# Low halves of the mixes and the final addition from GpSimd to VectorE, with three queues reordered

### What is the reference?

```python
# attention-like block, n = 8192 tokens, 16 heads of 32
x_shift = jnp.roll(x, shift=1, axis=1)
def mix(m, W, bias):
    return (m * x + (1.0 - m) * x_shift) @ W.T + bias
g, r, k, v = mix(mg, Wg..), mix(mr, Wr..), mix(mk, Wk..), mix(mv, Wv..)
kv = k * v
acc = decay * acc + kvt            # a scan along the tokens
wkv = accs + u * kv
ln = layernorm of r * wkv per head
out = (sigmoid(g) * ln) @ Wo.T + Wo_b
...
# feed-forward block: routing over 64 tiles in 8 clusters
cluster_idx = argmax(calibrate(xf @ cluster_sigs.T))
tile_idx = cluster_idx * 8 + argmax(calibrate(tile scores of that cluster))
comp = tanh(gelu(xf @ compress_w1 + b1) @ compress_w2 + b2)
mag = small spline of comp, with the weights of tile_idx
y = layernorm(xf + mag * directions[tile_idx] * output_scale) * gamma + beta
...
x = x + layernorm(attention(layernorm(x)))
x = x + layernorm(ffn(layernorm(x)))
```

### What was edited?

- `finish` (the last addition, x1 + xf) goes from GpSimd to VectorE, and so do the low parts of V, K and GATE; VectorE already had the low part of R. GpSimd keeps the reciprocal roots and the shifts.
- On VectorE the order changes: both residual additions come before `delta` and the mixes of the next step; the low parts of V sit between the mixes of V and K, those of K are taken at the start of the next pass; the heads' `normalise` of chunks 0 and 1 comes before `affine`; `receive` 1 and 2 come after the first residual addition.
- On TensorE the centering of chunks 2 and 3 moves ahead of the compression matmuls and of V 1; the turning of the one-hot rows, the table matmuls and the two first direction matmuls each move one projection chunk earlier or later as the diff shows.
- On ScalarE the squares of heads 2 and 3 move ahead of the values, and the high parts of V behind the two `normalise_first`.

```diff
@@ gpsimd
-            def finish(s, p):
-                for g in (2 * p, 2 * p + 1):
-                    pool.wait_ge(zn_done, G * s.n + g + 1)
-                    pool.tensor_tensor(x1[s.u][:, g, :], x1[s.u][:, g, :], xf[:, g, :],
-                                       ALU.add).then_inc(fin_done, 1)
...
-                if do_proj:
-                    low_part(s, GATE, 0)
-                    low_part(s, GATE, 1)
...
-                    finish(e, 0)
...
-                    finish(e, 1)
...
-                    low_part(a, V, 0)
...
-                    low_part(a, V, 1)
-                    low_part(a, K, 0)
-                    low_part(a, K, 1)
@@ scalar
+                if do_norm:
+                    square_heads(h, 2)
+                    square_heads(h, 3)
                 if do_proj:
                     values(s, 0)
...
-                    square_heads(h, 2)
-                    square_heads(h, 3)
...
                 if do_norm:
                     squares_out(h, 2)
-                if do_mix:
-                    high_part(a, V, 0)
-                if do_norm:
                     squares_first(h, 0)
                     squares_out(h, 3)
                     close_squares("b", h, 1)
-                if do_mix:
-                    high_part(a, V, 1)
...
                     turned_rows(h, 0)
                     normalise_first(h, 1, e if do_end else None)
+                if do_mix:
+                    high_part(a, V, 0)
+                    high_part(a, V, 1)
@@ tensor
                     project(s, V, 0)
+                if do_norm:
+                    center_chunk(h, 2)
+                    center_chunk(h, 3)
                 if do_end:
                     (compression matmuls)
-                if do_proj:
-                    project(s, V, 1)
-                if do_norm:
-                    center_chunk(h, 2)
-                    center_chunk(h, 3)
                 for p in range(2):
                     if do_proj and do_norm:
-                        project(s, V, 2 + p, h, (2 * p, 2 * p + 1))
+                        project(s, V, 1 + p, h, (2 * p, 2 * p + 1))
...
                     (one-hot rows turned)
-                    project(s, K, 0)
+                    project(s, V, 3)
                     (table matmuls)
-                    project(s, K, 1)
+                    project(s, K, 0)
                     directions_group(e, 0)
                     directions_group(e, 1)
+                    project(s, K, 1)
@@ vector
+            def finish(s, p):
+                for g in (2 * p, 2 * p + 1):
+                    dve.wait_ge(zn_done, G * s.n + g + 1)
+                    dve.tensor_tensor(x1[s.u][:, g, :], x1[s.u][:, g, :], xf[:, g, :],
+                                       ALU.add).then_inc(fin_done, 1)
...
                 if do_end:
                     tile_scores(e)
+                if do_norm:
+                    gate_centered(h, 0)
+                    gate_centered(h, 1)
+                if do_proj and s.least >= 1:
+                    low_part(s, K, 0)
+                    low_part(s, K, 1)
...
                     normalise(h, 0)
                     normalise(h, 1)
                 if do_proj:
-                    decayed_sum(s, 1)
-                if do_end:
-                    directed(e, 1)
+                    low_part(s, GATE, 0)
+                    low_part(s, GATE, 1)
+                if do_end:
+                    affine(e, 0)
                 if do_norm:
                     normalise(h, 2)
                     normalise(h, 3)
+                if do_end:
+                    directed(e, 1)
...
                 if do_proj:
-                    decayed_sum(s, 3)
+                    decayed_sum(s, 1)
+                if do_end:
+                    finish(e, 0)
+                if do_proj:
+                    decayed_sum(s, 2)
...
+                if do_norm:
+                    residual(h, 0)
+                if do_proj:
                     receive(s, 1)
                     receive(s, 2)
+                    decayed_sum(s, 3)
                     receive(s, 3)
...
+                if do_end:
+                    finish(e, 1)
+                if do_norm:
+                    residual(h, 1)
                 if do_mix:
                     delta(a)
                     for c in range(C):
                         mix_chunk(a, V, c)
-                if do_norm:
-                    residual(h, 0)
-                if do_mix:
-                    mix_chunk(a, K, 0)
-                    mix_chunk(a, K, 1)
-                if do_norm:
-                    residual(h, 1)
-                if do_mix:
-                    mix_chunk(a, K, 2)
-                    mix_chunk(a, K, 3)
+                    low_part(a, V, 0)
+                    low_part(a, V, 1)
+                    for c in range(C):
+                        mix_chunk(a, K, c)
```

More of the change, by code:

```diff
@@ L724, in body @@
                     values(s, 2)
+                if do_end:
+                    act.wait_ge(ohT_ps, e.n + 1)
+                    if e.least >= 1:
+                        act.wait_ge(dirs_ps, G * e.n)
+                    act.activation(ohT[:], turn_ps[0][:], ACT.Copy).then_inc(ohT_done, 1)
                 if do_mix:
@@ L731, in body @@
                 if do_end:
[L733 to L736, removed]
-                if do_proj:
-                    high_part(s, R, 1)
-                if do_end:
                     act.wait_ge(tables_ps, e.n + 1)
@@ L745, in body @@
                                    ACT.Copy).then_inc(tS_done, 1)
+                if do_proj:
+                    high_part(s, R, 1)
                 if do_mix:
@@ L1027, in body @@
                     last.then_inc(comp_ps, 1)
-                if do_proj:
-                    project(s, V, 1)
-                if do_norm:
-                    center_chunk(h, 2)
-                    center_chunk(h, 3)
                 for p in range(2):
                     if do_proj and do_norm:
-                        project(s, V, 2 + p, h, (2 * p, 2 * p + 1))
+                        project(s, V, 1 + p, h, (2 * p, 2 * p + 1))
                     elif do_proj:
-                        project(s, V, 2 + p)
+                        project(s, V, 1 + p)
                     elif do_norm:
@@ L1416, in body @@
                     tile_scores(e)
+                if do_norm:
[4 more added lines that the diff above has]
+                    low_part(s, K, 1)
                 for k in range(CURVE_LINKS):
-                    if do_norm and k in (0, 4, 7, 11):
-                        gate_centered(h, {0: 0, 4: 1, 7: 2, 11: 3}[k])
+                    if do_norm and k in (5, 9):
+                        gate_centered(h, {5: 2, 9: 3}[k])
                     if do_end:
@@ L1424, in body @@
                 if do_proj:
-                    for c in range(3):
+                    for c in range(C):
                         mix_chunk(s, R, c)
@@ L1428, in body @@
                     head_variance(h)
[L1429 to L1432, removed]
                 if do_end:
@@ L1435, in body @@
                 if do_proj:
-                    mix_chunk(s, GATE, 0)
-                    mix_chunk(s, GATE, 1)
+                    low_part(s, R, 0)
+                    low_part(s, R, 1)
                 if do_end:
@@ L1441, in body @@
                     key_times_value(s, 0)
+                    mix_chunk(s, GATE, 0)
+                    mix_chunk(s, GATE, 1)
                     key_times_value(s, 1)
-                    mix_chunk(s, GATE, 2)
                 if do_norm:
@@ L1451, in body @@
                     key_times_value(s, 3)
+                    mix_chunk(s, GATE, 2)
                     mix_chunk(s, GATE, 3)
-                if do_end:
-                    affine(e, 0)
                 if do_norm:
@@ L1458, in body @@
                 if do_proj:
-                    decayed_sum(s, 1)
+                    low_part(s, GATE, 0)
[3 more added lines that the diff above has]
+                if do_norm:
+                    normalise(h, 2)
+                    normalise(h, 3)
                 if do_end:
@@ L1462, in body @@
                 if do_norm:
-                    normalise(h, 2)
-                    normalise(h, 3)
                     low_heads(h, 0)
@@ L1468, in body @@
                     receive(s, 0)
-                    decayed_sum(s, 2)
                 if do_norm:
@@ L1475, in body @@
                 if do_proj:
-                    decayed_sum(s, 3)
+                    decayed_sum(s, 1)
+                if do_end:
+                    finish(e, 0)
+                if do_proj:
+                    decayed_sum(s, 2)
+                if s.least == 0:
+                    split_out()
+                if do_norm:
+                    residual(h, 0)
+                if do_proj:
                     receive(s, 1)
                     receive(s, 2)
+                    decayed_sum(s, 3)
                     receive(s, 3)
```

(6 more changed lines are left out.)

### What did one profiled run look like?

One profiled execution on the slowest core, in us unless ns is written; L12 is line 12 of the kernel. 1 busy time (PEld: TensorE's weight loads), 2 busy tenths in 40 slices (PEclk: granted clock), 3 DMA queues, 4 the chain that ended last, 5 costly groups with the idle time before them and its releaser, 6 DMA issues.

```text
span 3148.4 us, 40610 instructions
## 1 busy us (share of the span) xinstructions
PE 2803.8 (89%) x12356; PEld 2200.2 (70%) x12356; DVE 2195.6 (70%) x3809; ACT 1831.1 (58%) x3735; POOL 1308.7 (42%) x812
## 2 busy tenths in 40 slices
PE   6799889989889898889898899898898988898984
PEld 5577677767677777677676777676777776776763
DVE  6676777766778666777667777667786667776664
ACT  5465655556565556565556555565655565655444
POOL 2344354443453443444443544434534434444432
PEclk9899889898899898899898898988998988998986
DMA  7333333333343333342333333333433333423310
GB/s 260 127 120 121 121 134 132 110 120 108 121 145 108 119 121 111 129 142 98 121 120 121 133 131 110 120 108 121 145 107 120 121 111 129 144 96 121 107 67 27
DMA packets 93642, 380.11 MB, mean 121 GB/s; under 512 B 7058, under 2 KB 7698, under 8 KB 60948
## 3 DMA queue, kind: packets, MB, share of 16 engines
q1 hardware_dynamic: 93460, 378.41, 35.1%
HBM read 336.44 MB, written 41.94 MB: 120 GB/s over the span
## 4 chain that ended last, share of the span: by engine, by line
PE 27%; DVE 25%; issue 22%; POOL 19%; ACT 6%; DMA 0%; DVEq 0%; POOLq 0%; ACTq 0%; SPq 0%
POOL head_rs L493 11%; DVE raw_mix L1221 8%; POOL mix_lo L480 5%; PE proj_ps L955 4%; PE proj_ps L956 4%; PE proj_ps L957 4%; PE head_ps L1131 4%; DVE acc L1243 4%; PE turn_ps L1135 3%; ACT junk L580 3%; DVE xf L1406 2%; PE head_ps L978 2%; DVE xf L1410 2%; DVE tg L1268 2%; PE turn_ps L915 2%
## 5 line engine op out<-in xcount | busy, mean ns | idle before, releaser
L955 PE MATMUL proj_ps<-mix_hi,w_slot 128*128 128x512 f32 x2048 | 882.8, 431 | 11.0 <-POOL mix_lo L480 10.3
L956 PE MATMUL proj_ps<-mix_lo,w_slot 128*128 128x512 f32 x2048 | 822.7, 402 | 0.0
L957 PE MATMUL proj_ps<-mix_hi,w_slot 128*128 128x512 f32 x2048 | 816.2, 399 | 0.0
L1221 DVE SCALAR_TENSOR_TENSOR raw_mix<-dx,vec,xnT 128x512 f32<-128x512 f32 x512 | 482.2, 983 | 318.0 <-POOL mix_lo L480 313.3
L493 POOL TENSOR_TENSOR head_rs<-head_ve,mhalf 128x64 f32<-128x64 f32 x32 | 351.3, 10979 | 808.0 <-DVE head_ve L1272 808.0
L480 POOL TENSOR_TENSOR mix_lo<-raw_mix,mix_hi 128x1024 fp32r<-128x1024 f32 x192 | 456.5, 2385 | 209.1 <-ACT mix_hi L605 209.1
L955 PEld LDWEIGHTS proj_ps<-mix_hi,w_slot 128*128 128x128 f32 x2048 | 395.7, 193 | 103.8 <-issue 25.8
L957 PEld LDWEIGHTS proj_ps<-mix_hi,w_slot 128*128 128x128 f32 x2048 | 393.1, 192 | 95.6
L956 PEld LDWEIGHTS proj_ps<-mix_lo,w_slot 128*128 128x128 f32 x2048 | 395.5, 193 | 90.3 <-issue 15.1
L605 ACT ACTIVATE mix_hi<-raw_mix 128x1024 fp32r<-128x1024 f32 x256 | 266.1, 1052 | 141.0 <-DVE raw_mix L1221 134.5
L486 POOL TENSOR_TENSOR x<-x,xf 128x512 f32<-128x512 f32 x128 | 223.4, 1765 | 136.0 <-ACT xf L659 136.0
(11 more groups left out here) (184 smaller groups left out, 5161.2 us busy)
## 6 DMA issues: line engine op xcount, KB each, us to landing
w_slot<-w_stream SPq DMA_DIRECT2D x250, 1024.0 KB, 5.0
xa<-x SPq DMA_DIRECT2D x32, 1024.0 KB, 5.5
x<-x SPq DMA_DIRECT2D x32, 1024.0 KB, 5.3
out<-x SPq DMA_DIRECT2D x32, 1024.0 KB, 10.5
w_stream<-w_slot SPq DMA_DIRECT2D x2, 2048.0 KB, 9.5
w_plain<-w_proj SPq DMA_DIRECT2D x3, 1024.0 KB, 7.2
w_stream<-o_hi SPq DMA_DIRECT2D x2, 1024.0 KB, 4.5
w_stream<-o_lo SPq DMA_DIRECT2D x2, 1024.0 KB, 4.7
```

Source lines behind the costliest of these rows:

```text
L955: pe.matmul(proj_ps[m][:], weight[:, m, 0, cols], hi, start=(c == 0), stop=False)
L956: pe.matmul(proj_ps[m][:], weight[:, m, 0, cols], lo, start=False, stop=False)
L957: last = pe.matmul(proj_ps[m][:], weight[:, m, 1, cols], hi, start=False, stop=(c == C - 1))
L1221: dve.scalar_tensor_tensor(raw_mix[c // 2][:, c % 2, :], dx[:, c, :], vec[:, VEC_MV + q, c:c + 1], xnT[:, c, 0:T], ALU.mult, ALU.add).then ...
```

### How fast was the old version?

| what | value |
|---|---|
| time, median of 3 runs | 3154.09 us (3149.05 to 3154.86) |
| time of the profiled execution | 3150.17 us |
| span of the profiled execution | 3148.4 us |
| TensorE busy | 2803.8 us (89%) |
| VectorE busy | 2195.6 us (70%) |
| ScalarE busy | 1831.1 us (58%) |
| GpSimd busy | 1308.7 us (42%) |
| mean granted TensorE clock | 0.904 |
| chain that ended last | PE 27%, DVE 25%, issue 22%, POOL 19%, ACT 6% |
| VectorE busy in 1555 to 1565, 1565 to 1575, 1575 to 1585 us | 9.50, 9.96, 9.93 us of 10 each |
| TensorE busy in the same three stretches | 8.14, 7.85, 10.00 us of 10 each |
| two mixes (L1221) in a row, with GpSimd not in a wide operation | 1.42 us |
| one pass with gamma (L1410) where it was short / where it was long | 0.68 us / 2.84 us |

### Faster or slower?

Faster: a run takes 11.0% less time than it did.

| kernel | median | runs | ratio to before, 95% interval |
|---|---|---|---|
| before | 3151.57 us | 4 (3148.74 to 3154.86) | |
| after | 2804.68 us | 4 (2793.98 to 2813.55) | 0.8898 [0.8864, 0.8931] |

The profiled execution took 2813.55 us, its span is 2811.7 us.

A forecast was written before the change was run, and what follows sets the result against it. TensorE was taken to bound the kernel, held up by a queue through VectorE. Per step 3.5 + 2.5 + 1.5 less 2 us gives 5.5 us, times 31 is 170 us: 2985 us, 8 in 10 between 2890 and 3095.

The forecast's parts named there:

- the stop before the routing rows: TensorE's wait for the rows before the routing scores, 112.9 us in all; removing it was to save 3.5 us a step.
- the term for the clock: Scores and hidden layer, 16 us at a granted clock of 0.58; 2.5 us a step were to come back.
- the term for the stop before the heads are spread: TensorE's wait for the normalised heads, 117.5 us in all; moving affine behind two heads was to save 1.5 us a step.
- 2 us a step for new waits: Loss of 2 us a step: VectorE waits in order for ScalarE's high parts, GATE 1 behind a residual.
- The load of VectorE: Moved passes add 10.1 us a step, faster passes return 4.5 and 3.2; VectorE ends 2 us higher, about 72 of 90.
- The sum: Whole kernel: all gains less the new waits give 5.5 us a step, 170 us over 31 steps.

### Why was the prediction right on the direction and wrong on the size?

**The main cause.** The gain comes from taking the wide passes away from GpSimd, and not from the new order. With the work moved and the old order kept the kernel took 2784.3 us against 3148.8 before, 364.5 us less; with the new order and the work left on GpSimd it gained about 95 us (3049.7 us). The whole change gives 346.9 us, so the new order on top of the moved work costs about 20 us (2804.7 against 2784.3, ratios to before 0.8898 and 0.884, with intervals that don't overlap). The work on GpSimd did harm in two ways. VectorE's mixes waited 313.3 us for GpSimd's low parts of V and K (with these moved they waited 2.3 us, while a mix took 973 ns on average, nearly the 983 of before); and GpSimd's low parts of GATE stretched two passes of VectorE just ahead of a result that TensorE waits for. Behind each stop TensorE then worked at a lower clock.

Where the time went, for TensorE in one profiled execution each (us; mean granted clock):

| kernel | span | busy | idle | clock |
|---|---|---|---|---|
| before | 3148.4 | 2803.8 | 344.6 | 0.904 |
| the whole change | 2811.7 | 2625.1 | 186.6 | 0.956 |
| all the work moved, old order | 2783.0 | 2587.1 | 195.9 | 0.984 |
| only the low parts of V and K moved | 2920.1 | 2641.6 | 278.5 | 0.954 |
| only the low parts of GATE moved | 3011.5 | 2712.8 | 298.7 | 0.940 |
| new order, work left on GpSimd | 3047.9 | 2692.1 | 355.8 | 0.923 |
| only the residual additions first | 3003.9 | 2667.5 | 336.4 | 0.936 |

All do the same 12356 matmuls, and the granted clock is higher where they took less, so the fall in busy time is counted here as clock. The whole change saves 4.9 us a step of idle time and 5.6 us of clock.

**Right: which stop, and why.** The forecast laid the stop before the routing rows to mixes that wait for GpSimd's low parts, and put 3.5 us a step of idle time on it. With the low parts of V and K alone on VectorE the mixes waited 2.3 us instead of 313.3 and that stop fell from 112.9 to 35.7 us; in the kernel after it is 3.4 us, which is 3.4 us a step less.

**Wrong: the term for the clock.** This is the largest miss. The forecast gave the clock 2.5 us a step: it took half of what the 16 us of scores and hidden layer lack of full clock (6.7 us), less a part, and named no reason for the half. The matmuls of these two groups took 395.5 us before and 241.3 us after, 4.8 us a step, and TensorE's busy time fell by 5.6 us a step in all. Before, TensorE worked at 0.50 of full clock (1.2 GHz) for the 12 us from 1511 to 1523 us, behind a stop of 3.7 us, and all of that came back. With V and K alone moved the kernel took 2922.3 us against 3149.8, 7.1 us a step less, near the 3.5 + 2.5 us of the forecast; but it was 2.1 us of idle time and 5.1 us of clock, so the near hit of the sum is luck.

**Wrong: the term for the stop before the heads are spread.** The forecast gave it 1.5 us a step, as the part that moving `affine` behind the normalised heads would save. The whole stop went, 117.5 us in all or 3.7 us a step, and it had a clock term that the forecast put at nothing: TensorE's clock stood at 0.59 in the 4 us from 1567 us on, behind the stop. Two things each remove it. With only GATE's two low parts moved to VectorE and no order changed, the kernel took 3010.1 us against 3149.8, 139.7 us or 4.4 us a step less, and this stop was gone; part of the idle time came back in other waits, so that 1.4 us of it were idle time and 2.8 us clock in the profiled execution. With the new order and the work left on GpSimd it was gone too, but 214.7 us stood before the centering of the heads instead. The stretching was known: the forecast had mixes at 0.989 us that take 0.71 alone, and gamma passes at 1.478 that take 0.68. But it was booked as load, so many us a step returned to a VectorE that has time to spare, where it should have been placed. In the trace before, two passes that start while GpSimd takes a low part last 3.95 us longer than they need, both just ahead of the result that TensorE waits for, and the wait is 3.90 us. As load they are an eighth of the 30 us a step in which VectorE was idle; in that place they are a stop of TensorE.

The Trainium skill has the rule for it: the page "SBUF — State Buffer", section "Who interferes with whom", says that a VectorE instruction with two SBUF inputs contends with a GpSimd instruction that reads SBUF, and that whichever is issued second waits for the first. The trace agrees for GpSimd's wide passes, and in both directions. The mix (`dx` and `xnT`, both in SBUF) and the gamma pass ended 0.55 us behind GpSimd's low part, and with the work moved a root of GpSimd that took 0.70 us at its shortest took 2.37 us when it started within VectorE's `delta`, and ended 0.55 us behind that. Three `receive` passes with one input in PSUM, beside a GpSimd root that started at 1583.82 us, took 2.06 us together, no longer than elsewhere. The trace does not agree for GpSimd's root of the heads: it lasts 10.99 us, and VectorE's low parts that start inside it, with two inputs in SBUF, take 1.23 us as elsewhere. There the measurement decides.

**About right: 2 us a step for new waits, but not the waits that were named.** The forecast expected VectorE to wait for ScalarE's high parts and GATE 1 to wait behind a residual. VectorE waited 25.3 us in all for the high parts at its low parts, against 21.2 before. The new stop of TensorE, 84.5 us in all or 2.6 us a step, stands before the centering of heads 2 and 3, which waits until VectorE has taken the centered heads 0 and 1, and which the new order puts right behind the first chunk of V. At 1541 us VectorE starts `tile_scores` 3.65 us late without a wait that the profile shows, TensorE stops for 5.05 us, and the 4 us behind that run at a clock of 0.57. The late start is in the kernel before too (35.7 us in all, 12 times), where TensorE doesn't wait for what comes behind it. Over the same work in the old order the new order cost only about 0.6 us a step, and that is clock: TensorE's idle time is about the same (186.6 us with the new order, 195.9 with the old), but from 1000 to 2000 us the clock is 0.96 with the new order and 1.00 with the old one.

**The load of VectorE.** The forecast said 2 us a step more; busy time rose from 2195.6 to 2222.9 us, 0.85 us a step. Its "about 72 of 90 us" a step was a little high: 2195.6 us are 68.6 a step, 2 more would make 70.6, and it became 69.5 of 88. The low parts took 1.22 us each, as priced.

**The sum.** Against the 5.5 us of the forecast the clock brought 3.1 us a step more and the stop before spreading 2.2 more, the new waits took 0.6 more, and some tenths lie in small waits: 10.5 us in the profiled execution, 10.8 by the medians. By experiments a step gains 7.1 us from V and K, 4.4 from GATE (with about 0.6 us of uncertainty), nothing to be seen from the final addition, and loses 0.6 to the order: 10.9 us. What stays open: with the new order, the final addition on GpSimd makes the kernel some 14 us slower (2818.7 us) without more idle time of TensorE, at a slightly lower clock; which of the small changes in timing costs that clock was not traced.

### What carries over to other kernels?

When two engines share passes over SBUF, read the durations one by one and not as a mean: a pass that lasts three or four times as long as its neighbours, and ends right behind a pass of the other engine, may be a stop, and it is worth what the engine behind it waits. Price with a stop the clock behind it: here the clock gave back more (5.6 us a step) than the idle time did (4.9). Handing an engine more work can make it arrive earlier, if the work was taken from the engine that held it up: here VectorE took over 10 us a step and was busy under 1 us longer. And test a move of work and a change of order apart, since the order alone only carried the stops to the next place (its gain of about 95 us was clock), and on top of the moved work it cost a little.

### What did the runs show of the hardware that was not expected?

- Stretching goes both ways, and the later pass waits for the whole of the earlier one: a GpSimd root of 0.70 us took 2.37 us behind a VectorE pass of 2.28 us, and VectorE passes of 0.68 to 0.74 us took 2.53 to 2.84 us behind GpSimd passes of 2.4 us. In each case the second ended 0.55 us behind the first. But VectorE's low parts of 1.23 us that began inside a GpSimd root of 10.99 us were not stretched at all.
- The final addition on GpSimd gave VectorE about as much stretching as it spared it work: 2220.4 us busy with it on GpSimd, 2222.9 us with it on VectorE.
- What a stop of TensorE costs in clock depended on what came behind it. Before the change a stop of 3.72 us was followed by 12 us at half clock, when small score matmuls came next; one of 3.90 us, with projection matmuls next, was followed by 4 us at 0.59 and then 4 us at 0.98. With the first shortened, as with V and K alone on VectorE, the 32 score matmuls of a step ran at full clock (278 ns each against 409). With the residual additions alone put first, TensorE's idle time fell by only 8 us (344.6 to 336.4) and the kernel became 141.8 us faster.
